# Two runs of the expert tile loop, with the stores of output rows issued by ScalarE

## What was changed

For layer 0 the tile loop is made of two runs, quads 0 to 23 and 24 to 47, each with its own fill and drain. The sync engine issues loads alone. ScalarE issues the store of quad m one step after it copied the quad to `y_rows`, ahead of the next copy, and the last store of a run at the run's end. The first combine stands in step 26 instead of 31, so all 16 fall within the loop. Two waits of TensorE are fitted to the restart. Layer 1 keeps its order.

```diff
--- before.py
+++ after.py
@@ -933,6 +933,7 @@
         assert ROWS == ROWS0
         ys.append(env["ys0"])
     OVER = NP - 1 if gated else NP
+    RUNS = ((0, JQ), (JQ, QUADS)) if gated else ((0, QUADS),)
     sem = lambda n: env["semaphore"](pre + n)
     plain = lambda n: env["plain_semaphore"](pre + n)
     with ExitStack() as s:
@@ -1061,22 +1062,27 @@
                     for n in RWKV_IN:
                         sp.dma_start(env["c_in"][n][:, :], a[n]).then_inc(c_loaded, 16)
                 sp.wait_ge(lo_made, FROM + len(SPLIT))
-                for n in range(QUADS + LAG):
+                def load(n):
+                    part, q = divmod(n, JQ)
+                    if q == 0:
+                        for g in range(part * GPP, (part + 1) * GPP):
+                            sp.wait_ge(scattered[g], 16 * TPG * K)
+                    if n >= XB:
+                        sp.wait_ge(x_ps, FROM + n - XB + 1)
+                    sp.dma_start(x_rows[n % XB][:, :].rearrange("p (t c) -> p t c", c=P),
+                                 xs[part][q * GW:(q + 1) * GW].rearrange("(t p) c -> p t c", p=P)).then_inc(
+                                     loaded[n % XB], 16)
+
+                def store(m):
+                    sp.wait_ge(y_sb, FROM + m + 1)
+                    sp.dma_start(ys[m // JQ][m % JQ * GW:(m % JQ + 1) * GW].rearrange("(t p) c -> p t c", p=P),
+                                 y_rows[m % YB][:, :].rearrange("p (t c) -> p t c", c=P)).then_inc(stored[m % YB], 16)
+
+                for n in range(QUADS if gated else QUADS + LAG):
                     if n < QUADS:
-                        part, q = divmod(n, JQ)
-                        if q == 0:
-                            for g in range(part * GPP, (part + 1) * GPP):
-                                sp.wait_ge(scattered[g], 16 * TPG * K)
-                        if n >= XB:
-                            sp.wait_ge(x_ps, FROM + n - XB + 1)
-                        sp.dma_start(x_rows[n % XB][:, :].rearrange("p (t c) -> p t c", c=P),
-                                     xs[part][q * GW:(q + 1) * GW].rearrange("(t p) c -> p t c", p=P)).then_inc(
-                                         loaded[n % XB], 16)
-                    if n >= LAG:
-                        m = n - LAG
-                        sp.wait_ge(y_sb, FROM + m + 1)
-                        sp.dma_start(ys[m // JQ][m % JQ * GW:(m % JQ + 1) * GW].rearrange("(t p) c -> p t c", p=P),
-                                     y_rows[m % YB][:, :].rearrange("p (t c) -> p t c", c=P)).then_inc(stored[m % YB], 16)
+                        load(n)
+                    if not gated and n >= LAG:
+                        store(n - LAG)
                 if not gated:
                     for g in range(GROUPS):
                         sp.wait_ge(x_ready, FROM + g + 1)
@@ -1250,7 +1256,7 @@
                 def turn_x(q):
                     pe.wait_ge(loaded[q % XB], FROM + 16 * (q // XB + 1))
                     if gated:
-                        pe.wait_ge(h_sb, FROM + max(q - TURN_X - TURN_H, 0))
+                        pe.wait_ge(y_sb if q == JQ else h_sb, FROM + (q if q == JQ else max(q - TURN_X - TURN_H, 0)))
                     else:
                         pe.wait_ge(x_rest, FROM + q)
                     for t in range(TPG):
@@ -1279,7 +1285,7 @@
 
                 def down(n):
                     pe.wait_ge(h_sb, FROM + n + 1)
-                    pe.wait_ge(x_sb, FROM + min(n + DOWN + TURN_X, QUADS))
+                    pe.wait_ge(x_sb, FROM + min(n + DOWN + TURN_X, (n // JQ + 1) * JQ))
                     for t in range(TPG):
                         o = slice(t * P, (t + 1) * P)
                         col = pe.snap(cols[n % 4][t], min_val=0, max_val=top)
@@ -1324,19 +1330,21 @@
                                                 skip_group_check=True)
                     last.then_inc(y_ps, 1)
 
-                turn_x(0)
                 if gated:
-                    turn_x(1)
-                    for n in range(QUADS + DOWN):
-                        if n < QUADS:
-                            gate_up(n)
-                        if 0 <= n - TURN_H < QUADS:
-                            turn_h(n - TURN_H)
-                        if n + TURN_X < QUADS:
-                            turn_x(n + TURN_X)
-                        if n >= DOWN:
-                            down(n - DOWN)
+                    for first, end in RUNS:
+                        for q in range(first, first + TURN_X):
+                            turn_x(q)
+                        for n in range(first, end + DOWN):
+                            if n < end:
+                                gate_up(n)
+                            if first <= n - TURN_H < end:
+                                turn_h(n - TURN_H)
+                            if n + TURN_X < end:
+                                turn_x(n + TURN_X)
+                            if n - DOWN >= first:
+                                down(n - DOWN)
                 else:
+                    turn_x(0)
                     for n in range(QUADS * TPG + DOWN):
                         if n < QUADS * TPG:
                             up_wide(n)
@@ -1349,8 +1357,8 @@
 
             def combine_slot(n):
                 if gated:
-                    trio, i = divmod(n - JQ - 7, 3)
-                    return 2 * trio + i if trio >= 0 and i < 2 else None
+                    trio, i = divmod(n - JQ - 2, 3)
+                    return 2 * trio + i if trio >= 0 and i < 2 and 2 * trio + i < PT else None
                 trio, i = divmod(n - JT - 12, 3)
                 return 2 * trio + i if trio >= 0 and i < 2 and 2 * trio + i < PT else None
 
@@ -1471,18 +1479,28 @@
                         act.wait_ge(stored[q % YB], FROM + 16 * (q // YB))
                     nc.scalar.activation(y_rows[q % YB][:, :], bank_y(q)[:, :], ACT.Copy).then_inc(y_sb, 1)
 
-                x_out(0)
-                if gated:
-                    x_out(1)
-                    for n in range(QUADS + DOWN):
-                        if n < QUADS:
+                def y_store(m):
+                    act.wait_ge(y_sb, FROM + m + 1)
+                    act.dma_start(ys[m // JQ][m % JQ * GW:(m % JQ + 1) * GW].rearrange("(t p) c -> p t c", p=P),
+                                  y_rows[m % YB][:, :].rearrange("p (t c) -> p t c", c=P)).then_inc(stored[m % YB], 16)
+
+                for first, end in RUNS if gated else ():
+                    for q in range(first, first + TURN_X):
+                        x_out(q)
+                    for n in range(first, end + DOWN):
+                        if n < end:
                             silu_out(n)
-                        if 0 <= n - TURN_H < QUADS:
+                        if first <= n - TURN_H < end:
                             h_out(n - TURN_H)
-                        if n + TURN_X < QUADS:
+                        if n + TURN_X < end:
                             x_out(n + TURN_X)
-                        if n >= DOWN:
+                        if n - DOWN > first:
+                            y_store(n - DOWN - 1)
+                        if n - DOWN >= first:
                             y_out(n - DOWN)
+                    y_store(end - 1)
+                if not gated:
+                    x_out(0)
                 for n in range(0 if gated else QUADS * TPG + TURN_H):
                     if n < QUADS * TPG:
                         silu_out(n)
```

## The program it belongs to

```python
x = x + _layernorm(_L0_ffn_ref(_layernorm(x, axis=-1), ...), axis=-1)

# _L0_ffn_ref
logits = flat.astype(jnp.float32) @ router_w.T + router_bias
scores = jax.nn.softmax(logits, axis=-1)
topk_scores, topk_idx = jax.lax.top_k(scores, TOPK)      # TOPK = 4
topk_scores = topk_scores / jnp.clip(topk_scores.sum(axis=-1, keepdims=True), 1e-12, None)
h = jax.nn.silu(jnp.einsum('nd,ehd->neh', flat, gate_w)) * jnp.einsum('nd,ehd->neh', flat, up_w)
expert_out = jnp.einsum('neh,edh->ned', h, down_w)
sel = jnp.take_along_axis(expert_out, topk_idx[:, :, None], axis=1)
out = (sel * topk_scores.astype(flat.dtype)[:, :, None]).sum(axis=1)
out = out + jax.nn.silu(flat @ sgate_w.T) * (flat @ sup_w.T) @ sdown_w.T
```

## The kernel as it stood

| what | before |
|---|---|
| median of 3 runs | 1223.13 us (1222.17 to 1235.47) |
| the profiled execution's own time | 1225.14 us |
| its span in the trace | 1223.3 us |
| mean granted TensorE clock over the span | 0.838 |
| busy: PE / DVE / ACT / POOL | 875.6 / 779.6 / 659.1 / 514.4 us |

### One profiled run, no edit

How to read it: one execution, slowest core, us unless ns; L and a number is a source line. 1 busy time by engine, 2 the same in 40 slices (tenths; PEclk the granted TensorE clock), 3 DMA queues, 4 the chain that set the end, 5 groups by cost and what they waited for, 6 DMA issues and landing times. The chain is left out here.

```text
span 1223.3 us, 20133 instructions
## 1 busy us (share of the span) xinstructions
PE 875.6 (72%) x5730; PEld 700.7 (57%) x5732; DVE 779.6 (64%) x2421; ACT 659.1 (54%) x1352; POOL 514.4 (42%) x634
## 2 busy tenths in 40 slices
PE   3796666664439999929990556767677989999910
PEld 2633555553328889929990234444356979999910
DVE  5489699898775545201676599998877652115636
ACT  4355777774734236615661556776666645555500
POOL 0003555554146666652775775000003664035255
PEclk9998687776559999969995767888777999999965
DMA  7950000000601136526762111000022133223132
GB/s 206 289 171 1 1 0 0 0 0 6 240 26 45 43 116 183 167 80 186 198 161 69 47 46 36 1 0 1 1 64 111 44 102 104 60 81 92 40 95 60
DMA packets 133845, 97.01 MB, mean 79 GB/s; under 512 B 11649, under 2 KB 125697, under 8 KB 132737
## 3 DMA queue, kind: packets, MB, share of 16 engines
q1 hardware_dynamic: 121472, 70.79, 19.4%
q0 software_dynamic: 12288, 25.19, 7.3%
HBM read 45.61 MB, written 50.33 MB: 78 GB/s over the span
## 5 line engine op out<-in xcount | busy, mean ns | idle before, releaser
L1118 POOL DMA_INDIRECT e_xs<-h_tok,rows_of x128 | 128.8, 1007 | 102.0 <-DVEq L1607 35.4
L739 ACT ACTIVATE mask<-ps_q,k_neg 128x256 bf16<-128x256 f32 x256 | 101.0, 489 | 32.9 <-PE ps_q L853 32.9
L1131 POOL DMA_INDIRECT e_got<-e_ys,e_rows_of x64 | 66.3, 1035 | 115.6 <-DMA e_ys<-e_y_rows 87.5
L1770 DVE TENSOR_TENSOR e_hidden<-e_ps_gu,e_hidden 128x512 f32<-128x512 f32 x48 | 33.2, 691 | 113.6 <-ACT e_hidden L1455 113.5
L1267 PE MATMUL e_ps_gu<-e_w_all,e_x_turned 128*128 x384 | 92.5, 385 | 0.1
L853 PE MATMUL ps_q<-q_parts,pick 128*128 (+1 forms) x256 | 55.6, 355 | 51.7 <-DVE mask L651 46.0
L1460 ACT ACTIVATE e_hidden<-e_ps_up 128x512 f32<-128x512 f32 x80 | 47.8, 598 | 73.4 <-PE e_ps_up L1305 73.2
L1118 POOL DMA_INDIRECT e_xs<-h_tok,e_rows_of x64 | 66.2, 1034 | 49.8 <-DVEq L1607 19.9
L1131 POOL DMA_INDIRECT e_got<-e_ys,rows_of x64 | 65.2, 1019 | 45.7 <-DMA e_ys<-e_y_rows 26.5
L1322 PE MATMUL e_ps_y<-e_w_all,e_h_turned 128*128 x640 | 84.2, 275 | 0.0
L2275 POOL DMA_INDIRECT c_got<-e_ys,rows_of x64 | 71.2, 1113 | 29.8 <-issue 19.2
(11 more groups left out here) (411 smaller groups left out, 2640.1 us busy)
## 6 DMA issues: line engine op xcount, KB each, us to landing
e_x_rows<-e_xs SPq DMA_DIRECT2D x68, 256.0 KB, 2.9
e_ys<-e_y_rows SPq DMA_DIRECT2D x68, 256.0 KB, 2.6
e_xs<-zeros SPq DMA_DIRECT2D x2, 6144.0 KB, 34.2
e_w_all<-in_w SPq DMA_DIRECT2D x4, 1536.0 KB, 13.4
e_xs<-zeros SPq DMA_DIRECT2D x2, 2560.0 KB, 27.4
e_w_all<-in_w SPq DMA_DIRECT2D x4, 1024.0 KB, 10.9
x_tok<-in_x SPq DMA_DIRECT2D x4, 512.0 KB, 6.1
e_xs<-h_tok,rows_of POOLq DMA_INDIRECT x128, 2.3
```

Of the source, the lines that this page charges most:

```text
L739: last = nc.scalar.activation(mask[u][QS // 2 + j][keys][:, h * T:(h + 1) * T], psq[1][:, h * T:(h + 1) * T], ACT.Sign, bias=k_neg[u][:, k ...
L1118: nc.gpsimd.indirect_dma_start(out=xs[part], out_offset=bass.IndirectOffsetOnAxis(ap=rows_of[:, t * K + k:t * K + k + 1], axis=0), in_=til ...
L1131: nc.gpsimd.indirect_dma_start(out=got[t % GB][:, k * P:(k + 1) * P], out_offset=None, in_=ys[part], in_offset=bass.IndirectOffsetOnAxis(a ...
L1770: nc.vector.tensor_tensor(hidden[n % HB][:, :].rearrange("p (t c) -> p t c", c=P), ps_gu[n % 2][:, :].rearrange("p (t c) -> p t c", c=2 * ...
```

## Timing with the edit

The edit saved 1.5% of the run time.

The changed kernel takes 1207.3 us (1204.19 to 1209.31, 10 runs) against 1225.18 us before on the same chips (1222.17 to 1235.47, 10 runs). The ratio is 0.9847, 95% interval 0.9823 to 0.9871: 1.5% faster, which is 17.9 us by the two medians. The predicted 1201 us was 6.3 us too low, within its range. Of these, 2.2 us lie in the start of the sum, which took 1223 us for the kernel before where the ten runs give 1225.18; the predicted gain was 22 us, so the gain itself came out 4.1 us short.

The account below looks back on a forecast made before the run. The prediction took a hand-over to bound the kernel: GpSimd's gathers waited for first-half stores held behind second-half loads. With gathers 26 us earlier, the loop limits, the stage ends 22 us earlier, and 1223 - 22 = 1201 us, range 1194 to 1210.

Parts of the forecast that it names:

- the start of the sum: Whole kernel: the time before the change, taken as 1223 us, from which the gain of 22 us was subtracted.
- The hand-over: Between layer 0's halves: first-half stores queue behind second-half loads, which wait for the scatter; GpSimd idles 26.53 us before gathering.
- The rival: ScalarE's store issue: at 1.9 us it lengthens steps by 0.8 us, giving 1223 us; chances 0.05 within 1%, 0.02 slower.
- the fresh start: Tile loop's second run, from the load of 544.61: about 9 us ahead of before, less 2 to 4 us for TensorE's clock.
- the terms it lists for this: Stage end, after the last gate product: the last two combines at 1.51 us each, then a residual of 6 us.
- its residual of 6 us: Stage end: 6 us after the last two combines, with the stage ending near 642.

## Review

### Why the prediction was nearly right, and 6 us too low

**The hand-over, as predicted, is the cause.** Before the change GpSimd ended its second scatter at 543.2 us and then sat idle for 26.53 us, until the first half's last output quads were stored; only then could it gather, and the gathers set the end of the stage. The forecast was that this wait would go. It did: the first half's last store was issued at 536.35 us, during the scatter (the forecast had it stored by 541), and the wait is 2.08 us, for the scatter's own landing. The first gather started at 552.59 us instead of 569.73, the next stage at 648.27 instead of 664.71, and the kernel took 0.9847 of the time before (0.9823 to 0.9871).

**It is the drain that does it, not the engine that stores.** The drain is the end of the first of the two runs, in which its last quads are finished before the second run starts. In a single run the first half's last quads are finished in steps that stand behind the second half's first load, and that load waits for the scatter. With two runs they are finished during the scatter. With the two runs kept and the stores put back on the sync queue the kernel took 1204.43 us, ratio 0.9818: the gain is whole. With ScalarE storing in a single run and the combines in their old steps it took 1234.63 us, ratio 1.0071: no gain but a small loss. Drained between two runs, and otherwise the same as that kernel, it took 1215.17 us: the drain alone is worth 19.5 us there. The Trainium skill's page "DMA: Bandwidth & Descriptors", in the section "Issuing engines are not separate DMA queues", says that DMAs of the scalar, sync and gpsimd engines end up on the same 16 DMA engines and interleave, and that spreading them only saves issue time on the sequencer. The two runs that move the stores alone agree that nothing is gained; the loss in the single run is more than the section speaks of.

**Half of the gain needs the earlier combines.** The prediction took the gathers to run without a stop once they had begun, as they had before the change. They did: from the first to the end of the last they took 84.7 us, where the forecast had 628 - 543.5 = 84.5. But that needs VectorE to free their four buffers in time, which the prediction did not price. With the first combine back in step 31 of the loop instead of 26 the kernel took 1215.17 us: the gather of the fifth tile waited 10.95 us for a buffer, and only some 9 of the 18 us were left.

**ScalarE's issue is free, as predicted.** The rival was that issuing a store costs ScalarE so much that each step gets longer. It shows 0.45 us in each step of 3.50 us, and ScalarE's idle time before the SiLU stayed at 1.13 us, so the steps got no longer.

**The step that was off is the end of the scatter.** The sum started the gathers at 543.5 us, because it took the end of the scatter's last instruction at 543.2 us as fixed, and no wait behind it: "The gathers can start at 543.5, 26 us earlier." The first gather came at 552.59, 17.1 us earlier and 9.1 us behind the forecast. The other durations held within 1.5 us: from the second run's first load to the last gate product the forecast had 631 - 544.61 = 86.4 us, the trace 637.24 - 551.92 = 85.3 us. (Before the change it was 93.1 us; the fresh start gained 7.8 us, although the granted clock was 0.55 from 552 to 560 us.) From the last gate product to the next stage it had 642 - 631 = 11 us, the trace 11.0 (the terms it lists for this give 9.7 us, as its residual of 6 us behind the last combine was 7.5 us, before as well as after). Of the 9.1 us, 1.8 us are the wait of 2.08 us for the scatter's landing, where the forecast had 0.3. It moves only the gathers, and since the gathers were forecast to end 3 us ahead of the loop, it hardly shows in the time. The other 7.3 us count in full: the scatter ended that much later than before, and both the gathers and the loop's second run start from there. Two things moved it.

- 4.3 us: the scatter itself became longer, 199.7 us instead of 195.4 us. GpSimd waits after every eighth scatter for the landing. In the middle of the first run it waited 3.36, 4.05 and 3.97 us, where it had waited 2.56, 2.12 and 2.46 us. The amount moved there is the same (192 GB/s from 480 to 511 us in both traces); new is that ScalarE's store and the sync queue's load start within 0.01 us of each other. With ScalarE's store moved behind the next copy, 0.9 us after the load, the waits were 2.94, 2.09 and 2.92 us and the scatter 197.8 us in one trace, 3.26, 3.30 and 2.10 us and 198.3 us in another. With the stores back on the sync queue it was 198.3 us. In all four traces with both starts in the same moment, the changed kernel's two and those of the single run and of the old combines, the scatter took 199.7 to 201.4 us; in the three others with ScalarE's later store or the sync queue's stores 197.8 to 198.3 us. So the same moment costs the scatter some 1.5 to 3.5 us. What it costs the kernel isn't shown: the time differed by 3.0 us in the one pair taken on one chip, but there the scatter also started 2.5 us apart, and the intervals of the ratios touch. The rest of the longer scatter is put down to the drain's stores, which now fall into it: one wait near its end was 3.1 to 4.1 us in those three traces, 2.04 us before. This is read from the rows and not tested by a run.
- 3.0 us: the scatter started later, at 350.77 us instead of 347.81. The attention stage ahead of it ran at a granted clock of 0.69 in the stretch from 120 to 180 us, where it was 0.75 before. A second trace of the changed kernel, on another chip, has 351.00 us and 0.69 again, so chance in one run is unlikely. With only the combines' steps put back, which stand far behind this stage, it was 348.26 us and 0.72. The code there is the same; why the clock differs stays open.

Behind the stage the kernel gained 1.9 us more, by the spans of the two traces; what gained it was not looked for. Together: 24.5 us of waiting removed, 7.3 us lost ahead of it, 0.7 us lost between the first gather and the next stage (17.1 against 16.4 us), 1.9 us gained behind, which is 18.4 us, against a difference of the two spans of 18.3 us.

### What to carry to other kernels

Where a software pipeline runs across a border at which its input has to wait, its last items wait with it, and so does whoever needs them; drain it at the border if the drain fits into the wait. A transfer moved to another engine's queue gained nothing by itself here, and the moment at which it starts counts: two queues that are released by the same event start together and can slow a third stream. When a wait of 26 us is removed, price what comes next in its place by its new neighbours and not by its old end, and move the consumers, here the combines that free the gather's buffers, along with the producers.

### What the runs showed that was not expected

- GpSimd's wait after every eighth scatter was 2.02 to 2.04 us with little other traffic. In the middle of the loop's first half, beside a load and a store of 256 KB in each 3.5 us step, it was 2.1 to 3.0 us where the two were issued 1.5 us apart on one queue, 2.1 to 3.3 us where the store came 0.9 us behind the load on a second queue, and 3.3 to 4.2 us where they were issued together on two queues, in all four traces that have this. The page "DMA: Bandwidth & Descriptors" of the Trainium skill says, in "Queues, rings and completion order", that each DMA engine takes turns between the queues for which it has work, packet by packet. That would let two busy queues take more turns away from the scatter's than one; no run here tells this apart from the larger amount that is in flight at once.
- The start of the scatter, in front of which nothing was changed, lay between 347.81 and 351.00 us, and within 0.3 us in the two traces of each of the two kernels that were traced twice. Small changes late in this program came with a shift of up to 3.2 us in front of them, and a comparison of two traces should subtract it. By the times, the earlier combines were worth 9 us; the trace without them started its scatter 2.5 us earlier, and from the first gather to the next stage it was 10.5 us longer.
